# Graph attention on one core: the values' bias added by VectorE, and the values' projections moved in TensorE's order

**Trace summary.** One profiled execution on the slowest core, in us unless ns is written; L12 is line 12 of the kernel. 1 busy time (PEld: TensorE's weight loads), 2 busy tenths in 40 slices (PEclk: granted clock), 3 DMA queues, 4 the chain that ended last, 5 costly groups with the idle time before them and its releaser, 6 DMA issues.

```text
span 54.5 us, 902 instructions
## 1 busy us (share of the span) xinstructions
PE 46.4 (85%) x270; PEld 20.2 (37%) x270; DVE 38.2 (70%) x111; ACT 33.7 (62%) x60; POOL 28.2 (52%) x29
## 2 busy tenths in 40 slices
PE   1999899999999958989898999999999899797000
PEld 0321464541574413334232333321324564496000
DVE  2002993798555998989989873979999991438630
ACT  4400355852831994999999995987679972242600
POOL 2992891475000287558799787768949900000000
PEclk9999999999999999999999999999999999999985
DMA  0696995327889533437000000000000000000033
GB/s 0 123 390 249 369 406 197 92 54 222 218 175 302 144 96 101 110 102 211 12 0 0 0 12 0 0 6 0 0 0 0 0 0 12 0 0 0 0 96 96
DMA packets 4502, 5.17 MB, mean 95 GB/s; under 512 B 641, under 2 KB 3074, under 8 KB 4498
## 3 DMA queue, kind: packets, MB, share of 16 engines
q1 hardware_dynamic: 4178, 4.66, 28.2%
q0 software_dynamic: 160, 0.33, 2.0%
q10 hardware_dynamic: 160, 0.13, 0.8%
HBM read 3.28 MB, written 0.26 MB: 65 GB/s over the span
## 4 chain that ended last, share of the span: by engine, by line
PE 56%; ACT 20%; DVE 8%; DMA 7%; issue 2%; SPq 1%; DVEq 1%; ACTq 0%
ACT probs L560 13%; PE row_ps L350 12%; PE col_ps L391 10%; PE mix_ps L416 7%; DMA k_in<-k_pack 7%; PE row_ps L416 6%; ACT stacks L552 4%; PE col_ps L394 4%; PE mix_ps L359 3%; PE misc_ps L370 2%; PE mix_ps L357 2%; PE col_ps L453 2%; DVE stats L681 2%; PE col_ps L328 2%; DVE masked L655 1%
## 5 line engine op out<-in xcount | busy, mean ns | idle before, releaser
L655 DVE CUSTOM_DVE_ANT_0 masked<-row_ps,bias_rows 128x512 bf16<-128x512 f32 x32 | 21.0, 688 | 5.5 <-PE row_ps L350 4.9
L311 POOL TENSOR_TENSOR probs<-probs,adj_cols 128x512 int32<-128x512 int32 x14 | 18.3, 1310 | 10.6 <-ACT probs L560 10.0
L560 ACT ACTIVATE probs<-col_ps 128x512 f32<-128x512 f32 x32 | 17.8, 600 | 4.9 <-PE col_ps L394 3.0
L391 PE MATMUL col_ps<-stacks 98*128 98x512 bf16 x32 | 11.9, 383 | 1.5 <-ACT stacks L552 1.5
L350 PE MATMUL row_ps<-stacks 96*128 96x512 bf16 x26 | 9.7, 381 | 0.0
L391 PEld LDWEIGHTS col_ps<-stacks 98*128 98x128 bf16 x32 | 3.1, 97 | 8.0 <-ACT stacks L552 4.2
L350 PE MATMUL row_ps<-k_whole,q_first 128*128 128x512 f32 x12 | 5.9, 602 | 0.0
L671 DVE SCALAR_TENSOR_TENSOR probs<-probs,adj_cols 128x512 f32<-128x512 f32 x4 | 5.7, 1488 | 0.0
L394 PE MATMUL col_ps<-bias_cols,identity_b 128*128 128x512 bf16 x14 | 5.3, 380 | 0.0
L552 ACT CAST stacks<-misc_ps 2x512 bf16<-2x512 f32 x8 | 4.6, 577 | 0.3
L416 PE MATMUL mix_ps<-probs,values 128*32 128x512 f32 x32 | 4.3, 604 | 0.0
(11 more groups left out here) (79 smaller groups left out, 54.2 us busy)
## 6 DMA issues: line engine op xcount, KB each, us to landing
stacks<-parts SPq DMA_DIRECT2D x18, 64.0 KB, 2.1
adj_rows<-adj SPq DMA_DIRECT2D x4, 256.0 KB, 5.1
adj_cols<-adj_t SPq DMA_DIRECT2D x4, 256.0 KB, 5.0
k_in<-k_pack SPq DMA_DIRECT2D x1, 385.5 KB, 3.9
q_in<-q_pack SPq DMA_DIRECT2D x1, 321.5 KB, 3.1
stacks<-parts POOLq DMA_DIRECT2D x4, 64.0 KB, 2.1
x_rows<-x SPq DMA_DIRECT2D x1, 256.0 KB, 2.9
out<-normed SPq DMA_DIRECT2D x2, 128.0 KB, 1.9
```

The source lines that it names most:

```text
L311: nc.gpsimd.tensor_tensor(words, words, adj_cols[:, c, :], ALU.mult).then_inc(edges_kept_by_pool, 1)
L391: last = nc.tensor.matmul(ps, keys[0:SHIFTED_ROWS, h, c * PARTS:(c + 1) * PARTS], queries[0:SHIFTED_ROWS, h, :], start=True, stop=masked_l ...
L560: nc.scalar.activation(probs[:, h, c, :], col_ps[:, s % COL_BANKS, :], ACT.Exp, scale=SCORE_SCALE).then_inc(exps_done, 1)
L655: nc.vector.tensor_tensor_reduce(out=masked[:, i % MASKED_SLOTS, :], in0=row_ps[:, i % ROW_BANKS, :], in1=bias_rows[:, t, :], scale=-1.0, ...
```

**Timings so far.**

| | before |
|---|---|
| time, median of 2 | 56.6 us (56.49 to 56.71) |
| profiled execution, its own time | 56.28 us |
| its span in the profile | 54.5 us |
| TensorE matmuls busy | 46.4 us (85%) |
| VectorE busy | 38.2 us (70%) |
| ScalarE busy | 33.7 us (62%) |
| GpSimd busy | 28.2 us (52%) |
| TensorE, VectorE, ScalarE on the chain that ended last | 56%, 8%, 20% |
| mean granted clock of TensorE | 0.983 |

**Task.**

```python
msg = h_neigh[None, :, :] + E[edge_types]
q = (h_target @ Wq.T + bq).reshape(Bt, H, DH)
k = (msg @ Wk.T + bk).reshape(Bt, Bn, H, DH)
v = (msg @ Wv.T + bv).reshape(Bt, Bn, H, DH)
scores = jnp.einsum('bhd,bnhd->bhn', q, k) / np.sqrt(DH)
mask = adjacency[:, None, :] == 0
attn = jax.nn.softmax(jnp.where(mask, -1e9, scores), axis=-1)
attn = jnp.where(mask, 0.0, attn)
out = jnp.einsum('bhn,bnhd->bhd', attn, v).reshape(Bt, d)
x = _layernorm(x + out @ Wo.T + bo, axis=-1)
```

**Change tried.** The values' bias is loaded as 128 equal rows instead of one, behind the first adjacency columns. The bias matmuls (one row of ones times the bias) and the row of ones go; VectorE adds the bias while it moves the values out of PSUM, after its 13th row tile, where ScalarE copied them after its fourth exponential. The mask bias of column chunk 2 is made by VectorE after its fifth row tile instead of by ScalarE. TensorE's order around the first column tiles changes: chunk 2 of the values comes before the first maxima are turned, chunk 3 before the second, and the seventh row tile after the first column tile.

```diff
-            sp.dma_start(bv_row[:], bv).then_inc(bv_loaded, 16)
 ...
             load_cols(0)
             load_cols(2)
+            sp.dma_start(bv_all[:], bv.to_broadcast([PARTS, D])).then_inc(bv_loaded, 16)
 ...
             def project_values(c):
-                if c == 0:
-                    pe.wait_ge(bv_loaded, 16)
-                    pe.wait_ge(ones_row_ready, 1)
                 nc.tensor.matmul(mix_ps[:, c * D:(c + 1) * D], msg_t[:, c * PARTS:(c + 1) * PARTS], wv_t,
-                                 start=True, stop=False)
-                last = nc.tensor.matmul(mix_ps[:, c * D:(c + 1) * D], ones_row[:], bv_row[:], start=False, stop=True)
-                if c == CHUNKS - 1:
-                    last.then_inc(v_projected, 1)
+                                 start=True, stop=True).then_inc(v_projected, 1)
 ...
-            for i in range(2, LEAD - 1):
-                if i == FIRST_TILES:
-                    project_values(2)
-                    project_values(3)
+            for i in range(2, FIRST_TILES):
                 row_tile(i)
                 if i == TURN_FIRST_AT:
+                    project_values(2)
                     turn_max(0)
 
             col_tile(0)
+            row_tile(FIRST_TILES)
             row_tile(LEAD - 1)
             col_tile(1)
             col_tile(2)
+            col_tile(3)
             row_tile(LEAD)
-            col_tile(3)
             row_tile(LEAD + 1)
+            project_values(3)
             turn_max(1)
 ...
             max_rows(0)
-            bias_of(2)
             for s in range(N_HEADS * CHUNKS):
 ...
-                if s == VALUES_COPY_AFTER:
-                    act.wait_ge(v_projected, 1)
-                    nc.scalar.copy(values[:, :, :, 0:D_HEAD],
-                                   mix_ps[:].rearrange("p (c h d) -> p c h d", c=CHUNKS, h=N_HEADS)
-                                   ).then_inc(values_ready, 1)
 ...
                 if t == TILES - 1:
                     cut_max(h)
+                if i == BIAS_AFTER:
+                    late_bias_of(2)
+                if i == VALUES_AFTER:
+                    dve.wait_ge(v_projected, CHUNKS)
+                    dve.wait_ge(bv_loaded, 16)
+                    nc.vector.tensor_tensor(values[:, :, :, 0:D_HEAD],
+                                            mix_ps[:].rearrange("p (c h d) -> p c h d", c=CHUNKS, h=N_HEADS),
+                                            bv_all[:].rearrange("p (h d) -> p h d", h=N_HEADS).unsqueeze(1)
+                                            .to_broadcast([PARTS, CHUNKS, N_HEADS, D_HEAD]),
+                                            ALU.add).then_inc(values_ready, 1)
```

More of the change, by code:

```diff
@@ L72 @@
 TURN_FIRST_AT = 4
-VALUES_COPY_AFTER = 3
+VALUES_AFTER = 12
+BIAS_AFTER = 4
 MAX_ROWS_AFTER = 2
@@ L124, in graph_attention @@
         adj_cols = sb("adj_cols", [PARTS, CHUNKS, T], i32)
-        bv_row = sb("bv_row", [1, D], fp32)
-        ones_row = sb("ones_row", [1, PARTS], fp32)
+        bv_all = sb("bv_all", [PARTS, D], fp32)
         bo_all = sb("bo_all", [PARTS, D], fp32)
@@ L199, in graph_attention @@
         ones_ready = sem("ones_ready")
-        ones_row_ready = sem("ones_row_ready")
         value_ones_ready = sem("value_ones_ready")
@@ L382, in col_tile @@
                     pe.wait_ge(k_parts_ready, 3)
-                if s in (0, 2):
-                    pe.wait_ge(bias_cols_by_act, 1 + s // 2)
+                if s == 0:
+                    pe.wait_ge(bias_cols_by_act, 1)
+                if s == 2:
+                    pe.wait_ge(bias_cols_ready, 1)
                 if s == POOL_TILES[-1] + 1:
-                    pe.wait_ge(bias_cols_ready, 2)
+                    pe.wait_ge(bias_cols_ready, 3)
                 if s >= COL_BANKS:
@@ L540, in _ @@
                 stack(act, pair, 4, stacked_by_act[pair])
[L542 to L545, removed]
             act.wait_ge(mask_bias_ready, 1)
-            bias_of(0)
+            act.wait_ge(adj_cols_loaded[0], 16)
+            nc.scalar.activation(bias_cols[:, 0, :], adj_cols[:, 0, :], ACT.Identity, bias=mask_bias[:],
+                                 scale=-MASK_BIAS).then_inc(bias_cols_by_act, 1)
             def max_rows(h):
@@ L599, in _ @@
             nc.vector.memset(idle[:], 0.0).then_inc(idle_ready, 1)
-            nc.vector.memset(ones_row[:], 1.0).then_inc(ones_row_ready, 1)
             nc.vector.memset(mask_bias[:], MASK_BIAS).then_inc(mask_bias_ready, 1)
@@ L637, in normalise, with late_bias_of @@
                                         ALU.mult).then_inc(attended_ready, 1)
+            def late_bias_of(c):
+                dve.wait_ge(adj_cols_loaded[c], 16)
+                nc.vector.tensor_scalar(bias_cols[:, c, :], adj_cols[:, c, :], 0, MASK_BIAS, ALU.is_equal,
+                                        ALU.mult).then_inc(bias_cols_ready, 1)
             def cut_max(h):
@@ L660, in _ @@
                     cut_max(h)
+                if i == BIAS_AFTER:
[8 more added lines that the diff above has]
+                                            ALU.add).then_inc(values_ready, 1)
                 if i == N_HEADS * TILES - 1:
[L662 to L665, removed]
+                    late_bias_of(1)
+                    late_bias_of(3)
             for s in DVE_TILES:
```

**Forecast.** The prediction took a chain between TensorE and ScalarE to bound the stage, with slack on VectorE and GpSimd. First exponential about 2.6 us sooner, 0.4 us lost to one late head: 56.6 - 2.6 + 0.4 = 54.4 us, range 53.6 to 55.5.

**Effect.** The kernel now needs 3.7% less time.

The changed kernel took 54.44 us in the median of 11 runs (53.99 to 54.85), beside 56.49 us before in the same series: a ratio of 0.963, with a 95% interval of 0.959 to 0.968. That is 2.05 us, and 54.4 us was forecast. The profiled execution took 54.9 us, 0.46 us above the median; its first projection of the queries took 2.08 us, where the kernel before spent 1.58, so every later number of this trace is late. A second trace, of an execution of 53.93 us, follows among the experiments.

A forecast was written before the change was run, and what follows sets the result against it.

The forecast's parts named there:

- The early block of two projections with their biases: Early on the chain, ahead of everything that follows: two bias matmuls go, 0.82 us sooner.
- A bias matmul costs its own 0.41 us: On TensorE: four pairs of bias matmuls go, each counted at 0.41 us.
- the second block of projections and the row tile behind it: Between first maxima and first column tile: 1.78 us, most of which goes as the order moves the work elsewhere.
- ScalarE's copy of the values: 0.48 us on the chain, not counted: the second head's maxima will by then wait for VectorE's extra mask bias.
- 0.4 us back for a late VectorE: Mid-head, VectorE adds the values, some 0.65 us; its 1.1 us slack is mostly used, one late head costs 0.4 us.

**Why the prediction was right, and where its reasons were not.**

The main cause of the gain of 2.05 us is that the bias matmuls left TensorE. With them alone taken out of the kernel before, the time fell from 56.58 to 55.00 us, 1.58 us. The whole change without its reordering took 54.36 us beside 54.32 us for the whole change and 56.32 us before. The 0.4 us that this leaves for sending the values' copy from ScalarE to VectorE (1.96 less 1.58) is an estimate from two series whose intervals overlap; moving the copy alone wasn't run. The mask bias that moved with it had stood in a wait of ScalarE of 1.96 us for TensorE, so its going freed nothing there. The reordering alone, in the kernel before, gave 0.98 us (55.60 us); on top of the rest it gave 0.04 us in the times, less than these can tell.

Step by step, by the traces of one execution of the kernel before (56.28 us) and a second one of the changed kernel (53.93 us), since the first one of the changed kernel (54.90 us) began late. The first mix is TensorE's first product of masked exponentials and values; from it on both kernels take the same 20.0 us.

- **The early block of two projections with their biases, 0.82 us counted for two bias matmuls.** About right, at 0.64 us. The block took 1.46 us and takes 0.44 without biases, 1.02 us less, but TensorE then waits 0.22 us for VectorE's `k_whole` (in the first trace 0.19 us for ScalarE's bfloat16 parts). The first maxima were turned at 13.10 us instead of 13.74.
- **A bias matmul costs its own 0.41 us.** Too small. A block of two chunks shrank by 1.02 us for two biases, so each cost 0.51 us: the chunk's projection behind a bias took 0.42 us instead of 0.22.
- **1.78 us for the second block of projections and the row tile behind it, because the order moves them.** The size was right: from the first turn of the maxima to the first exponential the kernel went from 3.70 us to 1.91, which is 1.79 us. The order can do this by itself (3.70 to 1.84 us with the reordering alone), but the prediction gave it the whole, and there its argument failed. With the block left in its old place, the change without the order already shrank the stretch to 2.58 us, 1.12 us of it, since a block without biases and the row tile behind it take only 0.66 us. The order on top moves 0.67 us.
- **ScalarE's copy of the values, 0.48 us on the chain, isn't counted, because the second head's maxima will wait for VectorE.** Wrong. They were turned by 17.25 us, when ScalarE's first four exponentials ended at 17.24. From the first exponential to the second head's copy of the maxima the time fell from 2.57 us to 2.28, 0.29 us of the 0.48; without the reordering it fell to 2.09, all of it. With the reordering the four exponentials took 2.23 us in place of 2.06, which is most of the difference.
- **0.4 us back for a late VectorE.** The size was right, 0.37 us in the second trace (12.53 us from the second head's copy to the first mix, 12.16 before), but it swings: 0.86 us in the first trace. Of the reason about half is shown. The values' addition took 0.68 us where 0.65 was estimated, and in the kernel with a memset for the subtraction, where the addition is whole, 0.18 us are given back. The other part is the subtraction of four numbers that ends each head's maxima. Before, three of the eight met an operation of GpSimd and took longer than 0.17 us (longest 0.40); after, five do (longest 0.78 us in the first trace, 0.69 in the second). Cutting the addition to a 32nd left 0.46 us given back; the reordering alone, which puts no addition on VectorE, gave back 0.25 us.

In the second trace the terms are 0.64 + 1.79 + 0.29 - 0.37 = 2.35 us, which is also the difference of the two profiled executions; the medians differ by 2.05. The forecast sum of 0.82 + 1.78 - 0.4 = 2.2 us lay near both partly by luck, because an omission and an overcount were nearly equal: 0.29 us of ScalarE's copy left out, and 0.18 us too much for the early block.

What stays open is the worth of the reordering on top of the rest. The traces put the first mix at 29.82 us with it and at 30.31 without, 0.12 us of that from an earlier start, so 0.37 us of the first head's gain of 0.67 are still there. Of the 0.30 us lost on the way, 0.19 go before the second head's copy, mostly in the longer exponentials, and only 0.11 behind it, where VectorE is late in both kernels. But these are one trace each, of executions of 53.93 and 54.42 us; the medians, 54.32 and 54.36 us, differ by 0.04, and the intervals are about half a microsecond to either side. Whether any of it reaches the end isn't shown.

**What to carry to other kernels.**

Before a block of work is moved off the critical chain, ask what it takes once the change has also shrunk it: here leaving out the bias matmuls gave 1.6 us alone and moving the projections 1.0 us alone, but both together, with a third part, only 2.05 us. A one-row matmul that adds a bias isn't small: it cost TensorE 0.51 us, more than twice the projection of 0.22 us that it completed. An engine brought forward meets its neighbours at other moments, so even an instruction of 0.17 us can become the one that a head waits for.

**What the runs showed of the hardware.**

VectorE's subtraction of 128x4 numbers, with both inputs in SBUF, took 0.17 us when it began between GpSimd's operations and up to 1.23 us when it began just after one of GpSimd's multiplications of two tensors in SBUF; in the changed kernel the one that began at 26.20 us, 0.51 us into an operation of GpSimd, took 0.78 us, until 26.98. Here is that place in the timeline:

```profile
25.69 2.68 POOL L311 TENSOR_TENSOR probs<-probs,adj_cols 128x512 int32<-128x512 int32 x2 [0.71 <-ACT probs L552]
...
26.20 0.78 DVE L634 TENSOR_TENSOR neg_max<-neg_max 128x4 bf16<-128x4 f32 x1
...
27.04 0.20 PEld L364 LDWEIGHTS misc_ps<-identity_b,neg_max 128*2 128x2 bf16 x4 [0.58 <-DVE neg_max L634]
```

GpSimd's operations of this kind take 1.27 us each (the median of 14), so the first of the two ended near 26.96 us. In this trace all five of the subtractions that took longer than 0.17 us ended 0.01 to 0.03 us after one of GpSimd's; those of 0.17 us didn't. A memset in its place always took 0.06 us. The row maxima beside it, which read one of their two inputs from PSUM, took 0.67 to 0.69 us each, with and without GpSimd at work.

The Trainium skill says why, on the page "SBUF — State Buffer", section "Who interferes with whom": a VectorE instruction with two inputs in SBUF contends with a GpSimd instruction that reads SBUF, over a port pair that is locked exclusively, and one with at most one such input, outside VectorE's two-port modes, doesn't. The traces agree: up to 1.23 us for the subtraction with GpSimd at work, and at most 0.69 us, unchanged, for the row maxima with one input in PSUM.

The first projection of the queries took between 1.17 and 2.08 us in these traces, and the granted clock reads 1.00 in that stretch in all of them. It moves what follows: the first maxima were turned at 13.58 and 13.10 us in the two traces of the changed kernel. The six bfloat16 matmuls of 128x512 ahead of it took 2.74 us in every trace, 0.46 us each, where a later one of that shape adds 0.22 us to the chain. So TensorE's pace about doubles near this projection, which the granted clock doesn't show. That the moment of this rise is what differs between executions isn't shown.
